# Two graph layers: the order of the node tiles and the count of PE's inner loop

**Profile.** The page is one execution under the profiler, slowest core; times in us unless marked ns, Lnnn a source line. Parts: engine busy times, 40 slices in busy tenths (PEclk is TensorE's granted clock), DMA queues, the critical chain, the costliest instruction groups (busy, mean ns, idle before and its releaser), DMA issues.

```text
span 3506.8 us, 84437 instructions
## 1 busy us (share of the span) xinstructions
PE 2460.6 (70%) x19212; PEld 1817.5 (52%) x19213; DVE 1783.5 (51%) x4953; ACT 1198.5 (34%) x2306; POOL 1844.6 (53%) x1908
## 2 busy tenths in 40 slices
PE   1344566667788897344566777788898438999998
PEld 0112334445566676112334445566677327888887
DVE  8332334445555665132333444555566337777777
ACT  4000112233344554010112233344554125555554
POOL 1665565566565553565565666555552643333333
PEclk9555687899999999555677899999998559999999
DMA  7223232233332332222233333333335343322222
GB/s 225 81 82 104 80 88 81 85 88 88 87 88 85 86 91 61 83 80 85 85 95 89 94 96 101 100 101 102 105 106 165 109 132 116 97 69 69 69 69 59
DMA packets 164416, 331.13 MB, mean 94 GB/s; under 512 B 35518, under 2 KB 101786, under 8 KB 164216
## 3 DMA queue, kind: packets, MB, share of 16 engines
q0 software_dynamic: 90864, 245.38, 23.9%
q1 hardware_dynamic: 39608, 41.02, 4.0%
q10 hardware_dynamic: 33872, 43.92, 4.0%
HBM read 283.29 MB, written 49.07 MB: 95 GB/s over the span
## 4 chain that ended last, share of the span: by engine, by line
PE 41%; issue 28%; DVE 11%; DVEq 9%; another core or an unknown queue 6%; SPq 2%; ACT 2%; DMA 1%; ACTq 0%; POOLq 0%; POOL 0%
PE more_banks L1285 13%; PE sum_banks L1261 8%; PE sum_banks L1262 7%; PE more_banks L1412 4%; PE sum_banks L1412 3%; PE more_banks L1277 3%; DVEq L923 3%; DVE sel_more L923 2%; DVEq L920 2%; DVEq L922 1%; DVEq L905 1%; DVE stage L958 1%; PE sum_banks L1422 1%; PE sum_banks L1303 1%
## 5 line engine op out<-in xcount | busy, mean ns | idle before, releaser
L459 POOL DMA_INDIRECT ring<-table,row_tab x1568 | 1510.0, 963 | 1100.6 <-SPq L371 719.5
L1285 PE MATMUL more_banks<-weights,stage 128*128 128x256 f16 x5292 | 910.5, 289 | 16.9 <-issue 16.6
L1261 PE MATMUL sum_banks<-ring,sel_more 128*128 x780 | 255.4, 328 | 584.9 <-issue 387.3
L599 ACT ACTIVATE stage<-sum_banks,inv 128x256 f16<-128x256 f32 x784 | 327.4, 471 | 853.3 <-DVE inv L948 308.3
L923 DVE TENSOR_SCALAR sel_more<-lane,win_off,key_tab 128x128 f16 x780 | 259.9, 334 | 676.2 <-issue 384.9
L1285 PEld LDWEIGHTS more_banks<-weights,stage 128*128 128x128 f16 x5292 | 522.8, 103 | 133.8 <-issue 36.7
L1261 PE MATMUL sum_banks<-ring,sel 128*128 x1568 | 460.9, 294 | 139.5 <-issue 87.4
L914 DVE SCALAR_TENSOR_TENSOR sel<-lane,win_off,key_tab 128x256 f16<-128x256 f16 x792 | 349.5, 482 | 335.0 <-PE more_banks L1285 150.5
L571 ACT ACTIVATE stage<-more_banks 128x1024 f16<-128x1024 f16 x392 | 401.7, 1025 | 331.1 <-remote 314.0
L1261 PEld LDWEIGHTS sum_banks<-ring,sel_more 128*128 x780 | 80.9, 104 | 781.8 <-issue 774.3
L1262 PE MATMUL sum_banks<-ring,sel 128*128 x1568 | 460.9, 294 | 8.2 <-issue 8.0
(11 more groups left out here) (293 smaller groups left out, 2663.8 us busy)
## 6 DMA issues: line engine op xcount, KB each, us to landing
ring<-table,row_tab POOLq DMA_INDIRECT x1568
weights<-L_ffn_W ACTq DMA_DIRECT2D x96, 178.5 KB
stage<-L_ffn_W ACTq DMA_DIRECT2D x16, 1024.0 KB
edge_work<-lot_in SPq DMA_DIRECT2D x54, 260.0 KB
table<-edge_work SPq DMA_DIRECT2D x7, 896.0 KB, 4.4
table<-edge_work ACTq DMA_DIRECT2D x49, 128.0 KB
out<-acc SPq DMA_DIRECT2D x6, 1024.0 KB
acc<-x SPq DMA_DIRECT2D x6, 896.0 KB, 10.3
```

The source lines that it names most:

```text
L459: pool.indirect_dma_start(ring_rows[:, b % RING, 0:2 * D], None, tables[layer], bass.IndirectOffsetOnAxis(row_tab[:, b:b + 1], 0)).then_in ...
L599: act.activation(mean16[:, slot, h, 0:D], ps_sum[slot][h][:, 0:D], ACT.Copy, scale=inv[:, ds(c * 2 + h, 1)]).then_inc(mean_high[layer], 1)
L1261: pe.matmul(to[:, 0:D + 1], hot, ring_row[:, ds(at + D, D + 1)], start=first, stop=last, skip_group_check=True)
L1285: return [pe.matmul(ps_out[par], rows[:, xp * KD + k, :], w16[:, wp, k, r * D:(r + 1) * D], start=part == PART_ORDER[0] and n == 0, stop=p ...
```

**Starting point.**

- median of 3 runs (lowest to highest): 3498.61 us (3498.4 to 3508.57)
- the profiled execution: time, span: 3508.86 us, 3506.8 us
- granted TensorE clock, mean: 0.842
- busy: PE, DVE, ACT, POOL: 2460.6, 1783.5, 1198.5, 1844.6 us
- gathers on POOL (L459): 1568, 963 ns each
- further blocks (L1261 with sel_more): 780, 328 ns each, idle before them 584.9 us
- products with the weights (L1285): 5292, 910.5 us
- the chain that ended last, by engine: PE 41%, issue 28%, DVE 11%, DVEq 9%

**Reference program.**

```python
def _rgcn_conv(x, W, Wroot, b, src, dst, etype):        # 6250 nodes, 100000 edges, 8 relations, width 256
    seg = dst * R + etype
    sums = segment_sum(x[src], seg, N * R)
    cnt = segment_sum(ones, seg, N * R)
    mean = (sums / maximum(cnt, 1)[:, None]).reshape(N, R, -1)
    return x @ Wroot + b + einsum('nrd,rde->ne', mean, W)
h = relu(_rgcn_conv(_layernorm(x), W1, Wroot1, b1, src, dst, edge_type))
x = x + _rgcn_conv(h, W2, Wroot2, b2, src, dst, edge_type)
x = x + ffn(_layernorm(x))                              # 8 experts, each node takes its best two
# setup: dst = sort(floor(6250 * uniform ** 2)), so low node numbers have many more edges
```

**Modification.** The tiles are taken in nine runs of neighbours. At each border between runs the block that both sides share is gathered again, so there are 792 gathers in a layer. Tables of rows, keys and slot releases are built in the natural order and then copied run after run, each copy at a place read at run time and overwriting the tail of the copy before. Stores of single tiles read their address from a table. PE's loop over further blocks runs from a block number to an end that a table holds, and counts after the matmuls.

```diff
+    RUNS = ((0, 1), (13, 28), (1, 3), (28, 36), (3, 6), (36, 43), (6, 9), (43, 49), (9, 13))
+    COUNT = len(RUNS)
+    GATHERS = BLOCKS + COUNT - 1
...
-                for b in range(BLOCKS):
+                for b in range(GATHERS):
...
+            for r in range(COUNT):          # ScalarE, rows; later the same for key_tab
+                act.activation(row_tab[:, ds(run_to[r], BLOCKS)], row_src[:, ds(run_from[r], BLOCKS)], ACT.Copy).then_inc(tabs_set, 1)
+                act.wait_ge(tabs_set, r + 2)
...
                 def store_rows(t):
+                    act.load([tile_reg], tile_at[0:1, ds(t, 1)])
                     act.wait_ge(row_low, t + 1)
-                    act.dma_start(tables[1][ds(t * P, P), :], flat(rows16[:, ds(t, 1), :])).then_inc(table2_out, 16)
+                    act.dma_start(tables[1][ds(act.snap(tile_reg, min_val=0, max_val=NP - P), P), :], flat(rows16[:, ds(t, 1), :])).then_inc(table2_out, 16)
...
+            for r in range(COUNT):          # VectorE, ahead of setup_done
+                wins = slice(AT[r] * WPT, AT[r + 1] * WPT)
+                ins = v.tensor_scalar(lo[:, wins], lo[:, wins], run_shift[:, r:r + 1], None, ALU.add)
+                last = AT[r + 1] * WPT
+                v.tensor_scalar(run_end[:, r + 1:r + 2], upto[:, last - 1:last], 2.0 * last, None, ALU.add)
...
-            v.tensor_copy(pe_meta[0:1, :, 6], more_half[:, :, 0])
-            link(v.tensor_tensor(pe_meta[0:1, :, 7], more_half[:, :, 0], more_half[:, :, 1], ALU.add))
+            link(v.scalar_tensor_tensor(pe_meta[0:1, :, 6:8], by_half, 2.0, more_half, ALU.add, ALU.add))
...
+            v.wait_ge(tabs_set, COUNT + 1)
+            for r in range(COUNT):
+                link(v.tensor_scalar(free_row[:, ds(to[r], BLOCKS)], free_src[:, ds(of[r], BLOCKS)], run_steps[:, r:r + 1], run_end[:, r + 1:r + 2], ALU.add, ALU.min))
+            v.wait_ge(tabs_set, 2 * COUNT + 1)
+            link(v.tensor_copy(free_meta, free_row[:, 0:GATHERS]))
...
-                pe.reg_mov(since, 0)
-
-                def more_sums(to, block, count):
-                    with pe.If(count > 0):
-                        with pe.Fori(0, count) as i:
-                            pe.reg_add(since, since, 1)
-                            slot = pe.snap((block + i) & (RING - 1))
+                pe.reg_mov(since, 1)
+
+                def more_sums(to, block, end):
+                    with pe.If(end > block):
+                        with pe.Fori(block, end) as i:
                             pe.wait_ge(more_ready[layer], since)
+                            slot = i & (RING - 1)
                             at = (slot * PITCH).with_bounds(min_val=0, max_val=(RING - 1) * PITCH)
                             add_rows(to, flat(sel_more[:, ds(slot, 1), :]), at, False, True).then_inc(steps_done[layer], 1)
+                            pe.reg_add(since, since, 1)
...
-                        more_sums(to, need[h], count[0] if h == 0 else count[1] - count[0])
+                        more_sums(to, need[h], end[h])
```

More of the change, by code:

```diff
@@ L37, in build_program @@
     AHEAD = RING // 2
-    TURNS = BLOCKS // RING
+    RUNS = ((0, 1), (13, 28), (1, 3), (28, 36), (3, 6), (36, 43), (6, 9), (43, 49), (9, 13))
+    COUNT = len(RUNS)
+    ORDER = [t for a, b in RUNS for t in range(a, b)]
+    TAIL = ORDER.index(TILES - 1)
+    assert sorted(ORDER) == list(range(TILES))
+    assert [r for r in sorted(RUNS)] == list(RUNS[0::2] + RUNS[1::2])
+    AT = [sum(b - a for a, b in RUNS[:r]) for r in range(COUNT + 1)]
+    GATHERS = BLOCKS + COUNT - 1
+    TURNS = (GATHERS - RING) // RING
+    OVER = GATHERS - RING - TURNS * RING
+    USES = [len(range(s, GATHERS, RING)) for s in range(RING)]
+    LOOKS = WINDOWS + 2 * COUNT
     PITCH = 2 * D + 4
-    MASK = (1 << (BLOCKS + 3 * WINDOWS).bit_length()) - 1
+    MASK = (1 << (GATHERS + 3 * WINDOWS).bit_length()) - 1
     WSH, KSH = WIN.bit_length() - 1, P.bit_length() - 1
@@ L73, in build_program, with pieces, whole @@
     WAYS = CHUNK + 1
-    STORES = (TILES - 1) // 8 + 1
-    assert (TILES - 1) % 8 == 0
+    def pieces(first, last):
+        cuts = [(max(AT[r], first), min(AT[r + 1], last)) for r in range(COUNT)]
+        return [(a, b, ORDER[a]) for a, b in cuts if a < b]
+    def whole(first, last):
+        return [p for p in pieces(first, min(TAIL, last)) + pieces(max(TAIL + 1, first), last)]
+    STORES = len(whole(0, TILES)) + 1
     tables = [nc.dram_tensor(f"table{l}", [NP, 2 * D], f16, kind="Internal").ap() for l in range(2)]
@@ L97, in build_program @@
         ring_rows = ring[:, :].bitcast(f16).rearrange("p (s c) -> p s c", s=RING)
[L98 to L102, removed]
+        sels = sb("sels", [P, 2 * BLOCKS])
+        sel_flat = sels[:, 0:4 * P]
+        sel = sel_flat.bitcast(f16).rearrange("p (s h b n) -> p s h b n", s=2, h=2, b=2)
+        sel_more = sels[:, 4 * P:4 * P + RING * P // 2].bitcast(f16).rearrange("p (s n) -> p s n", s=RING)
+        tabs = sb("tabs", [P, 3 * GATHERS + 4])
+        row_tab = tabs[:, 0:GATHERS + BLOCKS].bitcast(i32)
+        key_tab = tabs[:, GATHERS:3 * GATHERS + 4]
+        free_meta = tabs[0:1, 2 * GATHERS + 4:3 * GATHERS + 4].bitcast(i32)
         win_off = sb("win_off", [P, WINDOWS + 4])
@@ L146, in build_program @@
         lot_meta = sb("lot_meta", [1, X + 1, 4], u16)
+        win_i = inv[:, 200:200 + 2 * Q].bitcast(i32).rearrange("p (a q) -> p a q", a=2)
+        moving = inv[:, 216:218]
+        run_rows = inv[0:1, 0:8 * (COUNT + 1)].rearrange("o (k r) -> o k r", k=8)
+        run_tab = inv[0:1, 8 * (COUNT + 1):8 * (COUNT + 1) + 2 * COUNT].bitcast(i32)
+        tile_at = extremes[0:1, :, :].rearrange("o a b -> o (a b)")[:, 0:TILES].bitcast(i32)
         raw_i = ring[0:NAT, 0:4 * ROW].bitcast(i32).rearrange("g (a e) -> g a e", a=4)
@@ L152, in build_program @@
         win_no = weights[:, 0:WINDOWS]
-        before16 = weights[:, 4200:4264].bitcast(f16)
+        before16 = weights[:, 4280:4344].bitcast(f16)
+        look_no = sels[:, 0:LOOKS]
+        key_src = sels[:, 0:2 * BLOCKS]
         win_hot = weights[0:NAT, 400:400 + WINDOWS // 2].bitcast(f16)
@@ L274, in build_program @@
         routed, zs_ready = sem("routed"), sem("zs_ready")
-        spots_after = 16 * TURNS * 2
+        assert len(set(USES[0:GROUPS])) == 1
+        spots_after = 16 * USES[0] * 2
         scattered = gathered[0:GROUPS]
@@ L325, in x_rows @@
             def x_rows(c):
-                tiles = CHUNK - 1 if c == CHUNKS - 1 else CHUNK
-                at = c * CHUNK
-                sp.dma_start(acc[:, at:at + tiles, :], x[at * P:(at + tiles) * P, :].rearrange("(t p) d -> p t d", p=P)).then_inc(x_in[c], 16)
+                for a, b, t in whole(c * CHUNK, (c + 1) * CHUNK):
+                    sp.dma_start(acc[:, a:b, :], x[t * P:(t + b - a) * P, :].rearrange("(t p) d -> p t d", p=P)).then_inc(x_in[c], 16)
             def store_first(c):
                 sp.wait_ge(low_ready, c + 1)
-                tiles = slice(c * CHUNK, (c + 1) * CHUNK)
-                sp.dma_start(tables[0][c * CHUNK * P:(c + 1) * CHUNK * P, :].rearrange("(t p) c -> p t c", p=P), rows16[:, tiles, :]).then_inc(table1_out, 16)
+                for a, b, t in pieces(c * CHUNK, (c + 1) * CHUNK):
+                    sp.dma_start(tables[0][t * P:(t + b - a) * P, :].rearrange("(t p) c -> p t c", p=P), rows16[:, a:b, :]).then_inc(table1_out, 16)
             x_rows(0)
@@ L362, in landed, with freed @@
                 def landed(turn, s):
-                    sp.wait_ge(gathered[s], turn * 16 + 16 * (TURNS * layer + 1))
+                    sp.wait_ge(gathered[s], turn * 16 + 16 * (USES[s] * layer + 1))
                     sp.sem_inc(rows_ready[layer], 1)
+                def freed(s):
+                    sp.wait_ge(steps_done[layer], sp.snap(regs[s], donate=True) & MASK)
+                    sp.sem_inc(slots_free[layer], 1)
                 for s in range(AHEAD):
                     landed(0, s)
-                with sp.Fori(0, TURNS - 1) as u:
+                with sp.Fori(0, TURNS) as u:
                     sp.load(regs, free_meta[0:1, ds(u * RING, RING)])
                     for s in range(RING):
-                        sp.wait_ge(steps_done[layer], sp.snap(regs[s], donate=True) & MASK)
-                        sp.sem_inc(slots_free[layer], 1)
+                        freed(s)
                         landed(u if s < AHEAD else u + 1, (s + AHEAD) % RING)
-                for s in range(AHEAD, RING):
-                    landed(TURNS - 1, s)
+                sp.load(regs, free_meta[0:1, TURNS * RING:(TURNS + 1) * RING])
+                for n in range(TURNS * RING, GATHERS - AHEAD):
+                    if n < TURNS * RING + OVER:
+                        freed(n % RING)
+                    landed((n + AHEAD) // RING, (n + AHEAD) % RING)
                 sp.sem_inc(rows_ready[layer], 1)
@@ L383, in _ @@
```

(119 more changed lines are left out.)

47 lines of the change are left out of this document (26 added, 21 removed).

**Outcome.** The edit cost 3.5% of the run time.

The changed kernel takes 3624.26 us (median), the kernel before 3502.43 us beside it: the ratio is 1.0352 (95% interval 1.0335 to 1.0369), 122 us slower. One of its nine executions took 9760 us, is left out of the ratio, and no run explains it. The profiled execution took 3630.86 us.

| stage | before | after | difference |
|---|---|---|---|
| setup, to the first selection | 99.6 | 118.4 | +18.8 |
| layer one | 1278.4 | 1297.7 | +19.3 |
| layer two | 1283.3 | 1378.1 | +94.8 |
| of this: light tiles, 13 to 48 | 609 | 687 | +78 |
| of this: heavy tiles, 0 to 12 | 674 | 691 | +17 |

What follows compares the result with a forecast made beforehand. Heavy tiles were taken as bound by the loop over further blocks and its waits, light ones by PE's matmuls. The sum: 3499 - 30 (loop) + 6 (gathers) - 10 (order) + 16 (setup) = 3481 us, range 3430 to 3530 us.

Steps and rivals of the forecast that it cites:

- What the change adds: Ahead of the first matmul: nine row copies at about 0.6 us and some forty small operations 0.19 us apart, 13 us.
- The loop on PE: PE's loop over further blocks: 0.08 us less for each of 780 blocks, 62 us, half counted as hidden: -30 us.
- The order: Heavy tiles that follow light ones begin at a higher clock: -10 us, called the least certain term.
- The setup: Path to the first matmul: copies and small operations add 13 us, with the tables' waits +16 us.
- The repeated gathers: One gather repeated at each of eight borders, 16 in both layers, 20 us; GpSimd's slack elsewhere leaves +6 us.
- The strongest way to slower: Gathers already hide PE's loop, the order changes no clock, setup and all repeated gathers stay: 3535 us; slower given 0.3.

**Why the prediction was wrong.**

Forecast were 3481 us, a gain of 18; measured is a loss of 122 us (ratio 1.0352). The main cause is program code that VectorE loads again and again in layer two. Its loop over pairs of tiles was moved by the instructions that the change puts ahead of it, and in each round five packets of code, 8.2 KB each, come over instruction queue 14: 124 in the layer where there had been 11. With 29 tiny operations put ahead of that loop, which do nothing but move it, the changed kernel took 3546 instead of 3624 us, and the packets were gone: 78 of the 122 us. The kernel before, its loop moved by 65 instructions, took 40 us more, with 121 packets in layer two and 27 of the 40 us there, while some 7 went to the added operations themselves; moved by 25 it lost nothing (ratio 1.0001).

Point by point:

- **What the change adds** is the step that failed. The prediction costed VectorE's new instructions as time in the setup only. It gave the loops of VectorE, whose source hardly changes, no term at all. Both of the large losses lie there: the place of layer two's loop in the code, 78 us, and one register operation more for each further block, because the selection buffers and key table are now cut from larger tensors. That alone, done in the kernel before, made VectorE's loop 0.99 instead of 0.89 us per block, and the kernel slower by 0.73% (0.44 to 1.01%), 25 us.
- **The loop on PE, -30 us.** Less register work per block was to save 0.08 us, a figure with no row behind it, and half of that was to be hidden. The mechanism was right, and its size off. Alone the new loop gained 12 us (ratio 0.9964). The loop became shorter than forecast, 0.92 instead of 1.08 us in the stretch read; over 780 blocks that would be 125 us, an estimate, and 12 reached the end: PE waited 288 us for VectorE's selections where it had waited 195. The gathers were named as what hides the saving; the trace names VectorE's loop, at 0.89 us a block, beside them. In the changed kernel, where that loop takes 0.99 us, the median of PE's blocks that follow the one before within 1.3 us is 0.99 us too, where the new loop alone has 0.95 (1.07 before).
- **The order, -10 us.** Heavy tiles behind light ones were to begin at a higher clock. No gain shows, and one of 10 us isn't excluded. With VectorE's loop moved by 30 instructions and the nine runs in natural order the changed kernel has ratio 1.0132 (1.0103 to 1.0161), with heavy and light in turn 1.0118 (1.0088 to 1.0148): 5 us apart, with some 15 either way. The clock tells more. Tiles 1 and 2 of layer two did begin at 0.85 in their first 10 us (0.50 before), but had 0.50 in the next 10, and 0.64 as a mean (0.63 before). Heavy tiles 3 to 5 ran at a mean of 0.71 (0.74 before) and took 131.3 us (129.5 before).
- **The setup, +16 us**, for nine copies and some forty small operations ahead of the first matmul: measured 18.8 us. The term held, though a copy took 0.86 us from start to start and not the 0.6 us assumed.
- **The repeated gathers, +6 us**, 16 more in both layers, were not measured alone. Loading 78, the longer VectorE loop 25, the setup 19 and PE's loop -12 make 110 of 122 us, if they simply add, which was not tested. The other 12 hold the gathers, whatever the run borders cost and what PE's loop does not gain beside the longer VectorE loop, and lie within the intervals.

The strongest way to slower that the prediction named, a hidden PE loop with all of the setup and gathers, gave 3535 us. It held neither of the two losses in VectorE's loops.

The page "Runtime: NRT & Kernel Launch" of the Trainium skill says in its section on instruction fetch mechanics that prefetch is sequential and that a taken branch "whose target isn't in the current 2-page window forces a DMA fetch of the target page before execution can continue". This trace agrees: at the branch back VectorE stood idle for 7.75 us, while three code packets began 2.4 us apart. By the same section code comes in blocks of 16 KiB; the packets of instruction queue 14, which it loads through, have 8.2 KB here, and how many of them the window holds these runs don't settle.

**What to carry to other kernels.**

Read the instruction queues of the page before and after: many more code packets than before, with an engine idle in issue at the end of each round, are the sign that a run-time loop is being loaded anew. Here moving it by 30 instructions was the cure; a shorter loop was not tried. A change to the code ahead of such a loop is a change to the loop, so a comparison of two versions is only fair when neither of them reloads its code. Where a loop's pace is set by register work, a buffer that is a tensor of its own can be cheaper than a slice of a larger one: 0.89 against 0.99 us a block here.

**What the runs showed of the hardware that was not expected.**

- Almost as many code packets cost very different amounts: 121 cost layer two 27 us where the kernel before was moved by 65 instructions, 124 cost it 76 us in the changed kernel. In the changed kernel three in a row, 2.4 us apart, come at the end of a round, ahead of the next selections, and VectorE stands for 7.75 us; in the other, two begin 0.3 us apart, the third 3.3 us later, and it stands for 5.45 us. Whether this is the whole difference is not shown.
- A granted clock of 1.00 can be a stretch without records. The changed kernel shows 1.00 from 170 to 260 us, but its first clock record is at 256.6 us. Its matmuls there have a mean of 0.27 us, as in the kernel before at 0.50; with the runs in natural order and records from 80.6 us on, the same stretch shows 0.52; and tile 0 was no faster (196.5 us, 185.9 before).
- PE's new loop, 0.92 us a block alone, took 1.07 us in tile 0 of the changed kernel, with 0.16 us between its two weight loads. Why stays open.
